# A recommender tower on one core: row numbers by DMA onto 128 partitions, tables in two pieces, a last z chunk by chunk

**Profiler page.** How to read it: one execution, slowest core, us unless ns; L and a number is a source line. 1 busy time by engine, 2 the same in 40 slices (tenths; PEclk the granted TensorE clock), 3 DMA queues, 4 the chain that set the end, 5 groups by cost and what they waited for, 6 DMA issues and landing times.

```text
span 432.5 us, 8533 instructions
## 1 busy us (share of the span) xinstructions
PE 381.8 (88%) x3220; PEld 369.0 (85%) x3220; DVE 212.7 (49%) x215; ACT 196.2 (45%) x291; POOL 283.4 (66%) x296
## 2 busy tenths in 40 slices
PE   0077888888999999999999999999999999998867
PEld 0067787878998999899989998999999998998866
DVE  1355858655654555556555646564646553502000
ACT  1123537352745374546454554455454646444211
POOL 4767857777777777777777777777777777710000
PEclk9999999999999999999999999999999999999966
DMA  5544713242424242434243424342333323320200
GB/s 130 165 159 135 209 44 83 70 96 68 102 63 96 69 90 73 89 78 89 72 84 78 83 77 83 79 83 79 74 87 79 82 65 91 72 49 1 40 12 1
DMA packets 70660, 35.48 MB, mean 82 GB/s; under 512 B 56357, under 2 KB 64661, under 8 KB 70642
## 3 DMA queue, kind: packets, MB, share of 16 engines
q0 software_dynamic: 9216, 18.89, 17.2%
q1 hardware_dynamic: 60906, 14.29, 15.4%
q10 hardware_dynamic: 520, 2.05, 1.2%
HBM read 29.22 MB, written 5.98 MB: 81 GB/s over the span
## 4 chain that ended last, share of the span: by engine, by line
PE 82%; DMA 7%; ACT 7%; SPq 2%; issue 1%; DVE 0%; ACTq 0%
PE ps_t L686 32%; PE ps_g L718 23%; PE ps_m L745 9%; PE ps_t L706 6%; DMA featT<-in_tbl_dram 6%; PE ps_m L757 6%; ACT featT L520 3%; PE ps_g L745 2%; ACT featT L512 2%; PE ps_id L669 2%; PE ps_m L766 2%; DMA gram_dram<-gout 1%; PE ps_g L757 1%; SPq L314 1%; SPq L324 1%
## 5 line engine op out<-in xcount | busy, mean ns | idle before, releaser
L385 POOL DMA_INDIRECT emb<-in_tbl_dram,idx x288 | 282.5, 981 | 96.1 <-issue 85.0
L418 DVE TENSOR_TENSOR onehot<-ps_id,row 125x1024 fp32r<-125x1024 f32 (+3 forms) x136 | 153.4, 1187 | 64.4 <-PE ps_id L669 59.9
L686 PE MATMUL ps_t<-onehot,tab_h 125*128 125x256 f32 (+1 forms) x562 | 148.2, 300 | 16.5 <-DVE tab_l L429 12.2
L686 PE MATMUL ps_t<-onehot,tab_l 125*128 125x256 f32 (+1 forms) x562 | 142.7, 290 | 0.0
L686 PEld LDWEIGHTS ps_t<-onehot,tab_h 125*128 125x128 f32 x562 | 112.5, 200 | 18.0 <-issue 16.2
L686 PEld LDWEIGHTS ps_t<-onehot,tab_l 125*128 125x128 f32 x562 | 112.7, 200 | 0.0
L718 PEld LDWEIGHTS ps_g<-featT 128*108 128x108 f32 x1024 | 98.7, 175 | 8.4 <-ACT featT L512 6.1
L718 PE MATMUL ps_g<-featT 128*108 128x108 f32 x1024 | 100.7, 259 | 5.3 <-ACT featT L512 5.1
L512 ACT COPY featT<-ps_t 128x512 f32<-128x512 f32 (+1 forms) x96 | 91.5, 1022 | 9.4 <-PE ps_t L706 9.1
L520 ACT COPY featT<-ps_t 128x256 f32<-128x256 f32 x64 | 38.4, 710 | 97.4 <-PE ps_t L686 97.4
L436 DVE COPY gout<-ps_g 108x864 f32<-108x864 f32 x32 | 33.9, 1058 | 71.8 <-PE ps_g L718 68.7
(11 more groups left out here) (51 smaller groups left out, 190.0 us busy)
## 6 DMA issues: line engine op xcount, KB each, us to landing
gram_dram<-gout SPq DMA_DIRECT2D x64, 91.1 KB
emb<-in_tbl_dram,idx POOLq DMA_INDIRECT x288, 2.6
z_raw<-gram_dram SPq DMA_DIRECT2D x32, 58.5 KB
emb<-in_r_dense_features_dram SPq DMA_DIRECT2D x16, 64.0 KB, 2.0
gout<-in_tbl_dram ACTq DMA_DIRECT2D x2, 500.0 KB
z_raw<-gram_dram SPq DMA_DIRECT2D x16, 52.0 KB
early<-in_W_pairs_dram SPq DMA_DIRECT2D x1, 702.0 KB
featT<-in_tbl_dram SPq DMA_DIRECT2D x1, 625.0 KB
```

Source lines behind the costliest of these rows:

```text
L385: pool.indirect_dma_start(emb[:, b, k, x, :], None, tables[n - 1][:, :], bass.IndirectOffsetOnAxis(ap=idx[:, b, n - 1:n], axis=0),).then_i ...
L418: nc.vector.tensor_tensor(onehot[:, buffer(x, e), 0:c, 0:w].bitcast(fp32r), numbers, mine, ALU.is_equal).then_inc(s_onehot, 1)
L686: last = nc.tensor.matmul(out, part[:, FIRST[x] + e * c + k, :].bitcast(fp32r), onehot[:, buffer(x, e), k, 0:width(x, i)].bitcast(fp32r), ...
```

**Old kernel.**

- time, median of 3: 434.23 us (434.13 to 434.75)
- profiled execution, its own time: 434.27 us
- its span in the profile: 432.5 us
- granted TensorE clock, mean: 0.983
- TensorE busy: 381.8 us (88%)
- GpSimd busy: 283.4 us (66%)
- VectorE busy: 212.7 us (49%)
- ScalarE busy: 196.2 us (45%)
- moved by DMA: 35.48 MB, 82 GB/s

**Task.**

```
# 2048 samples, D = 128, F = 26 tables of 1,000 to 125,000 rows
e = jnp.stack([tbl_f[ids[:, f]] for f in range(26)], axis=1)
combined = jnp.concatenate([dense[:, None, :], e], axis=1)          # 27 vectors a sample
inter = jnp.einsum('bnd,bmd->bnm', combined, combined)[:, TRIU_I, TRIU_J]   # 351 pairs
h = jnp.concatenate([dense, inter, dense], axis=1)                   # 607 columns
h = relu(h @ W_top1 + b_top1)                                        # 512
h = relu(h @ W_top2 + b_top2)                                        # 256
y = h @ W_top3
```

**Patch.** The wanted row numbers of the 8 looked-up features are handed in as an array of their own, laid out by feature and sample, and SyncE's queue copies them by DMA from DRAM onto all 128 partitions, two features at a time, half a pair ahead. spread_ids, its fp16 identity, its PSUM bank and the fp32 copies of the rows' numbers are gone; the comparison reads int32 from SBUF for both operands. Each looked-up table is loaded in two pieces (112 and 13 partitions), all from SyncE's queue. At the end, layers 2 and 3 of the last pair but one come after the last gram matrices, the last tile's stores are shared between two queues, its z comes in three chunks with a semaphore each, and its layer 1 is ordered by chunk with the dense one first, its layer 2 by block of h1.

```diff
-        ident16 = sb("ident16", [P, P], fp16)
-        row = sb("row", [LP, len(SIZES), MAXC])
-        ids_all = sb("ids_all", [P, TILES, F], i32)
-        ids16 = sb("ids16", [P, NL, TILES], fp16)
+        numbers = sb("numbers", [P, NL, 2 * P], i32)
...
+            def load_table(x):
+                source = tables[LOOK[x] - 1].rearrange("(p c) d -> p (c d)", c=LC[x])
+                sp.dma_start(raw[x][0:SPLIT], source[0:SPLIT]).then_inc(s_table[x], 16)
+                sp.dma_start(raw[x][SPLIT:LP], source[SPLIT:LP]).then_inc(s_table[x], 16)
...
+            def load_numbers(k, i):
+                x, before = 2 * k, turn(2 * k, i) - NL
+                if not static(before) or before >= 0:
+                    reach(s_onehot, HALF * (before + 2))
+                t0, n = tiles_of(x, i)[0][0], width(x, i)
+                source = looked_ids.rearrange("x (u t p) -> x u t p", t=TILES, p=P)
+                source = source[x:x + 2, 0, bass.ds(t0, n // P), :].rearrange("x t p -> x (t p)")
+                sp.dma_start(numbers[:, x:x + 2, 0:n], source.unsqueeze(0).to_broadcast([P, 2, n])
+                             ).then_inc(s_numbers[k], 16)
...
+            def both_tiles(i):
+                load_idx(i + 1, 0)
+                load_dense(i + 1, 0)
+                load_numbers(0, i + 1)
+                load_numbers(1, i + 1)
+                rearrange_gram(i, 0)
+                load_idx(i + 1, 1)
+                load_dense(i + 1, 1)
+                load_numbers(2, i + 1)
+                load_numbers(3, i + 1)
+                rearrange_gram(i, 1)
...
             load_idx(0, 0)
+            load_numbers(2, -1)
+            load_table(4)
             load_dense(0, 0)
-            sp.dma_start(ids_all[:], ids.rearrange("(p t) f -> p t f", t=TILES)).then_inc(s_ids, 16)
-            load_table(sp, 4)
-            load_table(sp, 6)
+            load_table(5)
+            load_numbers(3, -1)
+            load_table(6)
+            load_table(7)
             load_idx(0, 1)
             load_dense(0, 1)
...
             def one_hot(x, i, e):
...
-                numbers = ps_id[0:LP, x % 2, 0:w].unsqueeze(1).to_broadcast(shape)
-                mine = row[:, SIZES.index(LC[x]), e * c:(e + 1) * c].unsqueeze(2).to_broadcast(shape)
-                nc.vector.tensor_tensor(onehot[:, buffer(x, e), 0:c, 0:w].bitcast(fp32r), numbers, mine,
+                wanted = numbers[0:LP, x, 0:w].unsqueeze(1).to_broadcast(shape)
+                mine = row_i[:, SIZES.index(LC[x]), e * c:(e + 1) * c].unsqueeze(2).to_broadcast(shape)
+                nc.vector.tensor_tensor(onehot[:, buffer(x, e), 0:c, 0:w].bitcast(fp32r), wanted, mine,
                                         ALU.is_equal).then_inc(s_onehot, 1)
...
-            def spread_ids(x0, i):
...
                 for e in range(HALF):
-                    if e and x % 2 == 0 and not (final(i) and x + 2 >= NL):
-                        spread_ids((x + 2) % NL, i + (x + 2) // NL)
                     pe.wait_ge(s_onehot, half(x, i, e) + 1)
...
+            def last_layer1():
+                for zz in (ZC,) + tuple(range(ZC)):
+                    if zz < ZC:
+                        pe.wait_ge(s_last_zh, zz + 1)
+                        pe.wait_ge(s_last_zl, zz + 1)
...
             all_pairs(pe, pair)
...
+            for c2 in range(HC2):
+                layer2(PAIRS - 2, c2)
+            for c in range(HC1):
+                layer1(PAIRS - 1, c, 0)
+            layer3(PAIRS - 2)
+            pe.wait_ge(s_gram_v, 2 * TILES)
+            pe.wait_ge(s_gram_a, 2 * TILES)
+            for c2 in range(HC2):
+                layer2(PAIRS - 1, c2, 0)
+            last_layer1()
+            pe.wait_ge(s_y, PAIRS - 1)
+            layer3(PAIRS - 1, 0)
+            last_layer2()
+            layer3(PAIRS - 1, 1)
```

More of the change, by code:

```diff
@@ L10 @@
 ZC = 3
+LOOK_A, LOOK_B = (4, 6, 11, 13), (16, 17, 18, 19)
 ZP = PAIR_ROWS // ZC
@@ L29, in weight_rows, with dlrm_tower_kernel @@
     return rows
-def dlrm_tower_kernel(nc, dense, ids, tables, W1p, W1d, b1, W2, b2, W3, scr, y):
-    fp32, fp32r, fp16, i32 = mybir.dt.float32, mybir.dt.float32r, mybir.dt.float16, mybir.dt.int32
+def dlrm_tower_kernel(nc, dense, ids, looked_ids, tables, W1p, W1d, b1, W2, b2, W3, scr, y):
+    fp32, fp32r, i32 = mybir.dt.float32, mybir.dt.float32r, mybir.dt.int32
     ALU = mybir.AluOpType
@@ L47, in dlrm_tower_kernel @@
     HC1, HC2 = H1 // P, H2 // P
-    LP = 125
-    A, BB = (4, 6, 11, 13), (16, 17, 18, 19)
+    LP, SPLIT = 125, 112
+    A, BB = LOOK_A, LOOK_B
     LOOK = A + BB
@@ L117, in dlrm_tower_kernel @@
         b2_sb = sb("b2_sb", [P, HC2])
-        early = sb("early", [P, (ZC + 2) * H1])
-        w_raw = early[:].rearrange("p (z h) -> p z h", z=ZC + 2)
+        early = sb("early", [P, (ZC + 1) * H1])
+        w_raw = early[:].rearrange("p (z h) -> p z h", z=ZC + 1)
         h1 = early[:, 0:HC1 * 2 * P].rearrange("p (c s) -> p c s", c=HC1)
@@ L139, in dlrm_tower_kernel @@
         h2 = sb("h2", [P, HC2, 2 * P])
+        w_dense2 = h2[:].rearrange("p c s -> p (c s)")
         y_sb = sb("y_sb", [P, TILES])
@@ L153, in dlrm_tower_kernel @@
         ps_m = pb("ps_m", [P, BANK])
-        ps_id = pb("ps_id", [P, 2, 2 * P])
-        s_w1, s_w2, s_ids = sem("s_w1"), sem("s_w2"), sem("s_ids")
+        ps_l = pb("ps_l", [P, BANK])
+        s_w1, s_w2 = sem("s_w1"), sem("s_w2")
+        s_numbers = [sem(f"s_numbers{k}") for k in range(NL // 2)]
         s_table = [sem(f"s_table{x}") for x in range(NL)]
@@ L163, in dlrm_tower_kernel @@
         s_zld = [sem(f"s_zld{b}") for b in range(2)]
-        s_ident0, s_ident, s_ident16, s_row0, s_row, s_ids16, s_wsum = (
-            sem(n) for n in ("s_ident0", "s_ident", "s_ident16", "s_row0", "s_row", "s_ids16", "s_wsum"))
+        s_last_z = [sem(f"s_last_z{c}") for c in range(ZC)]
+        s_ident0, s_ident, s_row0, s_wsum = (sem(n) for n in ("s_ident0", "s_ident", "s_row0", "s_wsum"))
         s_w1_h, s_w1_l = sem("s_w1_h"), sem("s_w1_l")
@@ L170, in dlrm_tower_kernel @@
         s_tr, s_gram, s_p1, s_p2, s_py = (sem(n) for n in ("s_tr", "s_gram", "s_p1", "s_p2", "s_py"))
-        s_id, s_onehot, s_half = sem("s_id"), sem("s_onehot"), sem("s_half")
+        s_onehot, s_half = sem("s_onehot"), sem("s_half")
         s_use = sem("s_use")
@@ L174, in dlrm_tower_kernel @@
         s_zd_h, s_zd_l, s_zp_h, s_zp_l = sem("s_zd_h"), sem("s_zd_l"), sem("s_zp_h"), sem("s_zp_l")
+        s_last_zh, s_last_zl = sem("s_last_zh"), sem("s_last_zl")
         s_last1, s_last_h1, s_last2, s_last_h2, s_last3 = (
@@ L270, in out1 @@
         def out1(i, c, b=None):
-            if b is not None:
-                bank = ps_g[:, 0, c // 2] if b else ps_t[:, c // 2]
-                return bank[:, c % 2 * P:(c % 2 + 1) * P]
+            if b == 0:
+                return ps_t[:, c // 2, c % 2 * P:(c % 2 + 1) * P]
+            if b == 1:
+                return (ps_t[:, c] if c < 2 else ps_g[:, 0, c - 2])[:, 0:P]
             return ps_m[:, c % 2 * 2 * P:(c % 2 + 1) * 2 * P]
         def out2(i, c, b=None):
-            if b is not None:
-                return ps_g[:, 1, b, c * P:(c + 1) * P]
+            if b == 0:
+                return ps_g[:, 1, 0, c * P:(c + 1) * P]
+            if b == 1:
+                return ps_l[:, 0:P] if c else ps_g[:, 1, 1, 0:P]
             return ps_m[:, c * 2 * P:(c + 1) * 2 * P]
@@ L282, in columns, with store_lane @@
             return slice(0, 2 * P) if b is None else slice(b * P, (b + 1) * P)
-        def load_table(eng, x):
-            eng.dma_start(raw[x], tables[LOOK[x] - 1].rearrange("(p c) d -> p (c d)", c=LC[x])).then_inc(s_table[x], 16)
+        def store_lane(eng, b, j):
+            eng.dma_start(scr[b].rearrange("(n m j g) -> j n m g", n=N, m=N, j=LANES)[j],
+                          gout[N * j:N * (j + 1), j]).then_inc(s_scr, 16)
         @block.sync
@@ L311, in rearrange_gram @@
                     reach(s_zld[b], 64 * i)
-                lanes = scr[b].rearrange("(n m j g) -> j n m g", n=N, m=N, j=LANES)
-                for j in range(LANES):
-                    sp.dma_start(lanes[j], gout[N * j:N * (j + 1), j]).then_inc(s_scr, 16)
+                last = final(i) and b == 1
+                for j in range(LANES // 2 if last else LANES):
+                    store_lane(sp, b, j)
                 reach(s_scr, 64 * (t + 1))
@@ L325, in rearrange_gram @@
                                  cells[n0 * (N + 1):n1 * (N + 1)].rearrange("(n e) s -> n e s", e=N + 1)
-                                 [:, 1:SKEW + 1]).then_inc(s_zld[b], 16)
+                                 [:, 1:SKEW + 1]).then_inc(s_last_z[c] if last else s_zld[b], 16)
                 sp.dma_start(z_raw[ZP - SKEW:ZP, ZC - 1, cols],
-                             cells[SKEW + 1:SKEW * (N + 1):N + 1]).then_inc(s_zld[b], 16)
+                             cells[SKEW + 1:SKEW * (N + 1):N + 1]).then_inc(s_last_z[ZC - 1] if last else s_zld[b], 16)
+            def load_numbers(k, i):
```

(111 more changed lines are left out.)

**Outcome.** The edit cost 13.5% of the run time.

| | before | after |
|---|---|---|
| time, median of 4 | 434.49 us | 494.15 us |
| time, median without the profiled execution | | 493.24 us |
| ratio | | 1.1352 (1.13 to 1.1404) |
| profiled execution, its own time | 434.27 us | 499.78 us |
| its span | 432.5 us | 498.0 us |

The kernel became 13.5% slower.

What follows compares the result with a forecast made beforehand. TensorE was taken to bound the kernel before, with GpSimd hardly slower and setting the pace after the change. Gains would give about 410 us; held gathers add 45 us, so about 455 us, range 425 to 480 us.

Steps and rivals of the forecast that it cites:

- The way and the mechanism: One-hot comparison: with both operands in SBUF it holds GpSimd's gathers; slower by over 0.2% was given 0.75.
- The failed step: One-hot comparisons: 136 operations of about 1.15 us can hold a gather, about 0.5 us each; two thirds of 70 us, 45 us.
- about 410 us: Whole kernel: the time after what the change takes away, before the 45 us for held gathers is added.
- The two gains named, 13 and 9 us: spread_ids and table loads: some 13 of the first 20 us count; at the end, layer 1 and issues: about 9 us.
- The limit that the prediction put on the gain: GpSimd's gathers hardly pause until 380 us, so the last can move forward only by the few microseconds GpSimd waited.
- The strongest way to the other side: One-hot comparison: int32 comparisons with broadcast operands do not hold the gathers, giving about 410 us; faster by over 0.2% 0.24.
- the full 70 us: Held gathers: total cost of the 136 operations at a random phase, before two thirds are taken.

**Why the prediction was right in its cause and too low in its size.**

The main cause of the slowdown is that both inputs of the one-hot comparison came to lie in SBUF, and that a VectorE instruction of that kind holds the indirect DMAs that GpSimd issues. The 288 gathers (the indirect DMAs) grew from 981 to 1289 ns in the mean, 88.9 us in all, and GpSimd set the pace: 69% of the chain. Shown by three runs: with nothing but one operand of that comparison put in PSUM the changed kernel took 415.65 us and not 493.24 (the median without the profiled execution, the longest; 494.15 with it); and the kernel before, with nothing but that operand put in SBUF, took 483.32 us and not 435.03, and 515.68 us when its comparisons, as those of the changed kernel, did not wait for TensorE's spreading of the numbers either. In both of these the operand in SBUF was a tile of zeros, so that the look-up was left out and its instructions stayed.

- *The way and the mechanism.* The prediction took them from two rows of the kernel before: a gather begun inside a VectorE subtraction of two SBUF inputs took 1.36 us and not 0.94 and ended 0.81 us after it, while 153 us of comparisons with one input in PSUM left the mean gather at 981 ns. That held: in the changed kernel a gather ends 0.82 us after the comparisons that hold it. The Trainium skill says in "SBUF — State Buffer", section "Who interferes with whom", that a VectorE instruction with two SBUF inputs contends with a GpSimd instruction that reads SBUF, and that one with at most one SBUF input, outside the 2-port modes, does not. The traces agree on both sides (1289 and 1171 ns with two inputs there, 981 and 985 ns with one).
- *The failed step: "136 operations ... At a random phase each costs about 0.5 us, 70 us in all; some gathers slip in between two of them, so I take two thirds, 45 us."* The term was too small because a hold was taken to end with the one comparison that the gather met. Where that is so, the price was near: in the kernel before with both operands in SBUF each hold beside the comparisons ended with the one that the gather met, no gather took over 2 us, and the term was 48.3 us in time (483.32 less 435.03); in the changed kernel with a wait between the comparisons it was 25 us (440.33 less 415.65). In the changed kernel as it is, eight holds lasted through a whole run: a gather beside six comparisons took 7.76 us, and the eight (6.7 to 9.0 us each) make 54.6 us. The rest of the growth, some 34 us, is what short holds cost. The term measured 88.9 us in the gathers and 77.6 us in time (493.24 less 415.65), not 45.
- *Overlooked: the change itself makes the long holds possible.* Before, VectorE waited 59.9 us in all for spread_ids, in 24 places. That kept the comparisons to at most four in a row and 2 us or more behind the copy out of PSUM that comes ahead of them. With the numbers half a pair ahead those waits are gone, and six comparisons follow that copy without a gap. Taking the waits away in the kernel before with both operands in SBUF brought the same eight long holds as in the changed kernel, and cost 32 us more. The length of the run is not what does it alone: beside fourteen instructions of two SBUF inputs in a row, 28.99 to 45.00 us of the changed kernel, no gather took over 1.97 us. All sixteen gathers that were held so long in the two kernels begin during such a copy, or at most 0.04 us after it, with the run straight behind it. That the copy matters is read from these traces; no run tested it.
- *The rest of the change, "about 410 us".* Right within 6 us: with the hold taken away the kernel took 415.65 us, 18.9 us of span less than before. (The two gains named, 13 and 9 us, give 412 us, not 410.) Of the 18.9 us, 10.8 had been won when the last gram matrices but one began (355.99 and not 366.79 us), where some 13 were expected; the first table product begins at 11.84 and not at 20.98 us, but the last gather ends only 5.8 us earlier (374.47 and 380.28 us), and TensorE waits 8.0 us for gathers. From those gram matrices to the end it took 57.6 us and not 65.7: 8.1 us, where 9 were expected. That size is in part luck: the prediction let most of the last layer 1 (10.3 us) fall away, but its 48 products still stand in the chain, and take 5.47 us, since the granted clock was 0.98 there and 0.50 before. The limit that the prediction put on the gain, that GpSimd hardly pauses, shows in this run too: gathers are 54% of its chain.
- *The strongest way to the other side*, about 410 us if int32 comparisons with broadcast operands do not hold the gathers, was well priced, but they do hold them.
- *The range* ended at 480 us, which is 410 and the full 70 us. With holds that can last a whole run there is no such bound.

**What to carry to other kernels.**

Before an operand is moved from PSUM to SBUF, look at what the other input is and at what GpSimd does meanwhile: if both inputs then lie in SBUF and GpSimd issues indirect DMAs, each can be held, and keeping the small constant operand in PSUM cost VectorE nothing here (1184 and 1189 ns for the mean comparison) and was worth 77.6 us. A hold can last through a whole run of such instructions, as it did here where the run followed a copy out of PSUM without a gap; so a wait that is removed can make a neighbour's hold longer. An engine that is 66% busy in the page can be at its pace already: count its instructions with their issue time (288 times 1.25 us is 360 us of 432).

**What the runs showed of the hardware that was not expected.**

- A gather begun at 249.60 us, 0.05 us ahead of the first of six comparisons, was held through all six, 6.89 us, and finished 0.82 us after them. VectorE paid nothing: 1189 ns for the mean comparison, and 1187 before. The Trainium skill, in "SBUF — State Buffer", section "SBUF: two separate sides", says that of a VectorE instruction with two SBUF inputs and a GpSimd instruction that reads SBUF, the one that starts first has the shared port pair for the whole instruction. The trace does not settle whether this gather was first: one that is not held takes 0.94 us and a held one ends 0.82 us after the hold, so by estimate it needs what it is held for only 0.12 us after its start, when the first comparison had begun. That a hold goes on over six instructions is more than the sentence says.
- Whether a run let gathers in went with what stood directly ahead of it. Where VectorE had been idle or waiting ahead of the comparisons, a gather was held until the end of the one comparison it met and then let in: 1.88 and 1.96 us in a run of four, 1.96 and 1.97 us in the run of fourteen, 1.64 and 1.97 us in the kernel before with both operands in SBUF. Where the run came straight behind a copy out of PSUM, the gather was held to the end of the run. Two subtractions behind such a copy show it too: a gather begun at 74.41 us, 0.88 us ahead of them, took 2.32 us and ended 0.77 us after the second. Without the copy, a gather begun 0.03 us ahead of a run of four (at 328.43 us of the kernel before with both operands in SBUF) took 0.94 us. What the copy does stays open: no run took it away.
- TensorE's granted clock was lower where it had to wait for gathers: 0.71 from 366 to 380 us of the changed kernel, where it was busy 6.1 of 14 us, partly beside a gather of 7.76 us, against 1.00 in every stretch of the repeated pairs before. These are means of stretches in which the clock was at one or the other of its two levels (1.2 and 2.4 GHz). That this cost little, since GpSimd set the pace, is argued and was not tested.
